# Mixer inputs of a two-layer decoder: biases enter through TensorE, ScalarE reads PSUM, sequences run in pairs

## The edit

- Each bias is split into three bf16 parts by VectorE at the start, the parts go through a small DRAM tensor and come back as three rows of a bf16 tile that is zero elsewhere. Each projection gets a third matmul with a tile of ones, so the bias is in PSUM.
- ScalarE reads PSUM directly: Sigmoid for r; a copy and a Sigmoid for g; Square for k and v. GpSimd multiplies g's Sigmoid by the copy, in place of Silu.
- VectorE scales k and v from PSUM in two instructions of 128x512, in place of one of 128x1024 from SBUF. The order of the projections is r, g, k, v.
- Sequences start in pairs, every 8 rounds. The small vectors are loaded through ScalarE's queue.

```diff
     def vector(V, b, z, i):
...
-        for n in range(2):
-            mixture(V, z, i, n)
-            yield
-        for n in range(4):
-            biased_out(V, z, i, n)
-            if n < 2:
-                mixture(V, z, i, n + 2)
-            yield
-            if n < 3:
-                yield
-        kv = z.out[:, 1:3, :, :].rearrange("p a t c -> p (a t c)")
-        V.wait_ge(*z.biased.at(i, 3))
-        V.tensor_tensor(z.sq[:, :], kv, kv, ALU.mult).then_inc(*z.own.up())
+        for m in range(4):
+            mixture(V, z, i, m)
+            yield
+        yield
+        yield
+        yield
+        V.wait_ge(*z.squared.at(i))
+        V.tensor_reduce(flat(z.n2[:, :, :]), z.sq[:, :].rearrange("p (n d) -> p n d", d=D), AX.X, ALU.add).then_inc(*z.own.up())
...
-        V.tensor_tensor(z.res[:, 1:3, :, :].rearrange("p a t c -> p (a t c)").rearrange("p (n d) -> p n d", d=D),
-                        kv.rearrange("p (n d) -> p n d", d=D), rep(z.n2[:, :], 2, D), ALU.mult).then_inc(z.scaled.sem, 1)
+        for n in range(2):
+            V.tensor_tensor(z.res[:, 1 + n, :, :].rearrange("p t (h d) -> p (t h) d", d=D),
+                            bank[z.banks[n]][:, :].rearrange("p (n d) -> p n d", d=D), rep(z.n2[:, n, :], 2, D), ALU.mult
+                            ).then_inc(z.scaled.sem, 1)
         yield
 
     def scalar(A, b, z, i):
...
-        A.activation(z.res[:, 0, :, :], z.out[:, 0, :, :], ACT.Sigmoid).then_inc(z.squashed.sem, 1)
-        for _ in range(6):
-            yield
-        A.wait_ge(*z.biased.at(i))
-        A.activation(z.res[:, 3, :, :], z.out[:, 3, :, :], ACT.Silu).then_inc(z.squashed.sem, 1)
-        yield
+        A.activation(z.res[:, 0, :, :], two(bank[z.banks[0]][:, :]), ACT.Sigmoid).then_inc(z.squashed.sem, 1)
+        yield
+        A.wait_ge(*z.projected.at(i, 2))
+        if i:
+            A.wait_ge(*z.gated.at(i - 1))
+        A.copy(flat(z.gate_in[:, :, :]), bank[z.banks[1]][:, :]).then_inc(z.squashed.sem, 1)
+        A.activation(z.res[:, 3, :, :], two(bank[z.banks[1]][:, :]), ACT.Sigmoid).then_inc(z.squashed.sem, 1)
+        yield
+        for n in range(2):
+            A.wait_ge(*z.projected.at(i, 3 + n))
+            A.activation(z.sq[:, n * NT * C:(n + 1) * NT * C], bank[z.banks[n]][:, :], ACT.Square).then_inc(z.squared.sem, 1)
+            yield
         yield
         yield
         A.wait_ge(*z.summed.at(i))
...
     def tensor(T_, b, z, i):
         yield from z.norm.others()
         T_.wait_ge(*z.norm.normed.at(i))
+        if i:
+            T_.wait_ge(*z.scaled.at(i - 1))
         turn(T_, bank[z.banks[0]], z.h, chip.ident, z.turned.sem)
         yield
         yield
         yield
...
+        yield
+        for m, n in enumerate(ORDER):
+            T_.wait_ge(*z.mixed.at(i, m + 1))
+            if b == 0 and m == 0:
+                T_.wait_ge(*weights.at(0))
+                T_.wait_ge(*parts_in.at(0))
+            if m > 1:
+                T_.wait_ge(*z.squashed.at(i, 2 * m - 3))
             for t in range(NT):
...
+                lhsT = [z.mix[:, n, kt, t * P:(t + 1) * P] for kt in range(KC)] + [ones[:, :]]
+                last = project(T_, bank[z.banks[m % 2]], lhsT, [w[:, n, kt, :] for kt in range(KC)] + [biases[:, n, :]], col=t * C)
+            last.then_inc(z.projected.sem, 1)
+            yield
+            if m == 1:
+                yield
 
     def gpsimd(G, b, z, i):
         yield from z.norm.gpsimd(G, i)
+        for _ in range(8):
+            yield
+        G.wait_ge(*z.squashed.at(i))
+        G.tensor_tensor(flat(z.res[:, 3, :, :]), flat(z.res[:, 3, :, :]), flat(z.gate_in[:, :, :]), ALU.mult).then_inc(z.gated.sem, 1)
+        yield
 
     def all_of(program, engine):
-        rounds([program(engine, b, st.slots[b % 4], b // 4) for b in range(B)], [SPAN * (b // 4) + b % 4 for b in range(B)])
+        rounds([program(engine, b, st.slots[b % 4], b // 4) for b in range(B)], [SPAN // 2 * (b // 2) + b % 2 for b in range(B)])
...
+    def load_biases(S):
+        S.wait_ge(*parted.at(0))
+        S.dma_start(dr["bias_parts"].rearrange("s (n p k) -> p s n k", n=4, p=P), parts[:, :, :, :]).then_inc(parts_out.sem, DMA)
+        S.wait_ge(*parts_out.at(0))
+        S.wait_ge(*cleared.at(0))
+        S.dma_start(biases[0:3, :, :].rearrange("s n c -> s (n c)"), dr["bias_parts"]).then_inc(parts_in.sem, DMA)
```

More of the change, by code:

```diff
@@ L292, in mixer_inputs @@
     nc, io, dr, bank = chip.nc, chip.io, chip.dr, chip.bank
+    NAMES, ORDER = "rkvg", (0, 3, 1, 2)
     st = Stage(nc, "mi", 4)
-    w, bias = st.sb("w", [P, 4, KC, C]), st.sb("bias", [P, 4, C])
+    w = st.sb("w", [P, 4, KC, C])
+    bias, left = st.sb("bias", [P, 4, KC]), st.sb("bias_left", [P, 2, 4, KC])
+    parts, biases, ones = st.sb("bias_parts", [P, 3, 4, KC], BF16), st.sb("biases", [P, 4, C], BF16), st.sb("ones", [P, P], BF16)
     mixw, unmix = st.sb("mixw", [P, 4, KC]), st.sb("unmix", [P, 4, KC])
-    weights, unmixed = st.mark("weights_loaded", 12 * DMA), st.mark("unmixed")
+    weights, unmixed = st.mark("weights_loaded", 4 * DMA), st.mark("unmixed")
+    vectors, cleared = st.mark("vectors_loaded", 8 * DMA), st.mark("biases_cleared", 2)
+    split, parts_out, parts_in = st.steps("bias_split"), st.mark("bias_parts_out", DMA), st.mark("bias_parts_in", DMA)
+    parted = st.mark("bias_parted")
     for z in st.slots:
@@ L300, in mixer_inputs @@
         z.tmp, z.mix = z.sb("tmp", [P, 4, KC, T]), z.sb("mix", [P, 4, KC, T])
-        z.out, z.res = z.sb("out", [P, 4, NT, C]), z.sb("res", [P, 4, NT, C])
-        z.sq, z.n2 = z.sb("sq", [P, 2 * NT * C]), z.sb("n2", [P, 2 * NT * H])
+        z.res = z.sb("res", [P, 4, NT, C])
+        z.gate_in = z.sb("gate_in", [P, NT, C])
+        z.sq, z.n2 = z.sb("sq", [P, 2 * NT * C]), z.sb("n2", [P, 2, NT * H])
         z.norm = PowerNorm(z, chip.powers)
@@ L307, in mixer_inputs @@
         z.shifted, z.mixed = z.mark("shifted", 4), z.mark("mixed", 4)
[L308 to L311, removed]
+        z.projected, z.squashed, z.squared = z.mark("projected", 4), z.mark("squashed", 3), z.mark("squared", 2)
+        z.summed, z.rooted, z.scaled = z.mark("summed"), z.mark("rooted"), z.mark("scaled", 2)
+        z.gated, z.own = z.mark("gated"), z.steps("vector")
     def load(S, b):
@@ L316, in sync @@
     def sync(S, b, z, i):
-        for _ in range(8):
+        for _ in range(6):
             yield
@@ L323, in sync, with mixture @@
             yield
+        S.wait_ge(*z.squashed.at(i, 1))
+        S.wait_ge(*z.gated.at(i))
         S.wait_ge(*z.scaled.at(i))
-        S.wait_ge(*z.squashed.at(i))
-        for n, c in enumerate("rkvg"):
+        for n, c in enumerate(NAMES):
             S.dma_start(rows(dr[c][b]), z.res[:, n, :, :]).then_inc(z.stored.sem, DMA)
         yield
-    def mixture(V, z, i, n):
-        V.wait_ge(*z.shifted.at(i, n + 1))
+    def mixture(V, z, i, m):
+        n = ORDER[m]
+        V.wait_ge(*z.shifted.at(i, m + 1))
         for kt in range(KC):
[L333 to L342, removed]
+            last = V.scalar_tensor_tensor(z.mix[:, n, kt, :], z.hT[:, kt, 1:T + 1], mixw[:, n, kt:kt + 1],
+                                          z.tmp[:, n, kt, :], ALU.mult, ALU.add)
+        last.then_inc(z.mixed.sem, 1)
     def vector(V, b, z, i):
@@ L353, in vector @@
         yield
-        for n in range(2):
-            mixture(V, z, i, n)
+        for m in range(4):
+            mixture(V, z, i, m)
             yield
-        for n in range(4):
-            biased_out(V, z, i, n)
-            if n < 2:
-                mixture(V, z, i, n + 2)
-            yield
-            if n < 3:
-                yield
-        kv = z.out[:, 1:3, :, :].rearrange("p a t c -> p (a t c)")
-        V.wait_ge(*z.biased.at(i, 3))
-        V.tensor_tensor(z.sq[:, :], kv, kv, ALU.mult).then_inc(*z.own.up())
+        yield
[3 more added lines that the diff above has]
+        V.tensor_reduce(flat(z.n2[:, :, :]), z.sq[:, :].rearrange("p (n d) -> p n d", d=D), AX.X, ALU.add).then_inc(*z.own.up())
         yield
         V.wait_ge(*z.own.now())
-        V.tensor_reduce(z.n2[:, :], z.sq[:, :].rearrange("p (n d) -> p n d", d=D), AX.X, ALU.add).then_inc(*z.own.up())
-        yield
-        V.wait_ge(*z.own.now())
-        V.tensor_scalar(z.n2[:, :], z.n2[:, :], 1e-24, None, ALU.max).then_inc(z.summed.sem, 1)
+        V.tensor_scalar(flat(z.n2[:, :, :]), flat(z.n2[:, :, :]), 1e-24, None, ALU.max).then_inc(z.summed.sem, 1)
         yield
         V.wait_ge(*z.rooted.at(i))
-        V.reciprocal(z.n2[:, :], z.n2[:, :]).then_inc(*z.own.up())
+        V.reciprocal(flat(z.n2[:, :, :]), flat(z.n2[:, :, :])).then_inc(*z.own.up())
         yield
@@ L379, in vector, with shift @@
             V.wait_ge(*z.stored.at(i - 1))
-        V.tensor_tensor(z.res[:, 1:3, :, :].rearrange("p a t c -> p (a t c)").rearrange("p (n d) -> p n d", d=D),
-                        kv.rearrange("p (n d) -> p n d", d=D), rep(z.n2[:, :], 2, D), ALU.mult).then_inc(z.scaled.sem, 1)
+        for n in range(2):
```

(86 more changed lines are left out.)

## The computation

```python
h = layernorm(x)
h_shift = concat([zeros, h[:, :-1]], axis=1)
for c in "rkvg":                       # four mixtures, four 256x256 projections
    x_c = h * time_mix_c + h_shift * (1 - time_mix_c)
    y_c = x_c @ W_c.T + b_c
r = sigmoid(y_r)
k = y_k / max(norm of y_k over 16 channels, 1e-12)   # 16 heads of 16 channels
v = y_v / max(norm of y_v over 16 channels, 1e-12)
g = silu(y_g)
...   # scan over r, k, v; gate by g; attention, experts, state-space scan, attention, product keys
```

## The kernel as it stood

| | us |
|---|---|
| median of 3 runs | 6775.92 (6769.09 to 6778.87) |
| the profiled execution, its own time | 6773.77 |
| its span in the trace | 6772.0 |

### One profiled run, no edit

How to read it: one execution, slowest core, us unless ns; L and a number is a source line. 1 busy time by engine, 2 the same in 40 slices (tenths; PEclk the granted TensorE clock), 3 DMA queues, 4 the chain that set the end, 5 groups by cost and what they waited for, 6 DMA issues and landing times. The chain is left out here.

```text
span 6772.0 us, 179689 instructions
## 1 busy us (share of the span) xinstructions
PE 5948.6 (88%) x76196; PEld 4334.4 (64%) x76196; DVE 5573.5 (82%) x10530; ACT 3565.2 (53%) x8004; POOL 3712.8 (55%) x1743
## 2 busy tenths in 40 slices
PE   6467666799998999999999999999788889999999
PEld 5466666577777755555555555555466568888888
DVE  8899998555557879999999999999766587878886
ACT  4455554333333468888888888888455512222221
POOL 1477776111111259999999999999522122222232
PEclk8778777899998999999999999999899999999999
DMA  2332221111102430221212122120121000000000
GB/s 84 87 77 71 54 51 42 48 48 34 49 14 81 142 95 24 67 50 40 49 35 60 30 60 43 41 49 30 51 86 52 29 30 10 8 8 8 8 8 7
DMA packets 389084, 315.14 MB, mean 47 GB/s; under 512 B 169620, under 2 KB 357015, under 8 KB 387767
## 3 DMA queue, kind: packets, MB, share of 16 engines
q1 hardware_dynamic: 385814, 303.37, 15.5%
q10 hardware_dynamic: 2464, 0.26, 0.0%
HBM read 195.51 MB, written 108.00 MB: 45 GB/s over the span
## 5 line engine op out<-in xcount | busy, mean ns | idle before, releaser
L2347 POOL TENSOR_TENSOR ss_ch<-ss_h,ss_c_all 128x2048 f32<-128x2048 f32 x511 | 2326.0, 4611 | 33.2 <-DVE ss_h L2376 23.3
L2376 DVE TENSOR_TENSOR_SCAN ss_h<-ss_decay,banks 128x1024 f32<-128x1024 f32 x1024 | 2256.4, 2267 | 63.9 <-PE banks L2263 63.1
L2263 PE MATMUL banks<-ss_diag,ss_dxT 128*32 128x256 f32 x32768 | 1970.5, 381 | 25.6 <-DVE ss_h L2376 17.1
L2263 PEld LDWEIGHTS banks<-ss_diag,ss_dxT 128*32 128x32 f32 x32768 | 1007.5, 110 | 808.7 <-DVE ss_h L2376 196.8
L2327 ACT ACTIVATE ss_decay<-ss_dt,ss_neg_a 128x510 f32<-128x510 f32 x2048 | 1363.1, 714 | 253.2 <-DVE ss_h L2376 247.2
L2715 POOL TENSOR_TENSOR pk_blockhot<-pk_onehot,pk_parts 128x2048 bf16<-128x2048 bf16 x96 | 345.5, 3627 | 931.4 <-DVE pk_parts L2941 931.4
L2318 ACT ACTIVATE ss_diag<-ident,ss_bT 128x128 f32<-128x128 f32 x2016 | 690.8, 392 | 184.2 <-PE banks L2263 184.2
L773 PE MATMUL banks<-ms_rprod,ident 128*128 128x128 f32 x2048 | 465.4, 399 | 325.6 <-POOL ms_rprod L897 314.9
L2270 PE MATMUL banks<-ss_ch,ss_stacked 128*32 128x256 f32 x8192 | 635.5, 382 | 45.0 <-POOL ss_ch L2347 40.0
L773 PEld LDWEIGHTS banks<-ms_rprod,ident 128*128 128x128 f32 x2048 | 431.5, 257 | 353.1 <-POOL ms_rprod L897 274.7
L1006 POOL TENSOR_SCALAR l_ln_mv<-l_ln_mv 128x2 f32<-128x2 f32 x64 | 15.1, 236 | 987.0 <-DVE l_ln_mv L1001 987.0
(11 more groups left out here) (322 smaller groups left out, 9971.4 us busy)
## 6 DMA issues: line engine op xcount, KB each, us to landing
ss_dt<-keep_dt SPq DMA_DIRECT2D x256, 128.0 KB, 4.0
ss_c_all<-keep_cn SPq DMA_DIRECT2D x512, 64.0 KB, 2.1
keep_v<-ms_cx_values SPq DMA_DIRECT2D x32, 512.0 KB, 2.8
l_va<-keep_v SPq DMA_DIRECT2D x32, 512.0 KB, 4.3
l_kf<-keep_k SPq DMA_DIRECT2D x32, 256.0 KB, 3.2
keep_x<-l_x SPq DMA_DIRECT2D x32, 256.0 KB, 2.1
keep_xc<-si_xc SPq DMA_DIRECT2D x16, 512.0 KB, 3.3
keep_zs<-si_zs SPq DMA_DIRECT2D x16, 512.0 KB, 4.5
```

Of the source, the lines that this page charges most:

```text
L2263: m = T_.matmul(inp[u % 2][s * CB:(s + 1) * CB, g, :, t * P:(t + 1) * P], inputs[i % 2][0][:, g, t, u * CB:(u + 1) * CB], diag[slot][:, g, ...
L2347: G_.tensor_tensor(ch[u // 2 % 4][:, :, :, :, :].rearrange("p j g n t -> p j (g n t)"), h[u // 2 % 4][:, :, :, :, :].rearrange("p j g n t ...
L2376: V.tensor_tensor_scan(whole(h[u // 2 % 4][:, u % 2, :, :, :]), whole(decay[u % 4]), whole(inp[u % 2]), 0.0, ALU.mult, ALU.add).then_inc(s ...
```

## Timing with the edit

The edit hardly moved the run time (-0.29%).

The changed kernel takes 6755.41 us (median of 8 runs, 6751.56 to 6760.00), the kernel before 6775.07 us (8 runs, 6769.09 to 6781.95). The ratio is 0.9971, with a 95% interval of 0.9962 to 0.9980: 19.7 us less.

The account below looks back on a forecast made before the run. VectorE bounded the first stage before; after, TensorE is busiest, with a hole each pair. Savings of 26 us over eight pairs and 2 at the start, less 7 for waits, take 21 off 6775.9: 6755 us, 6738 to 6768 (8 in 10).

Parts of the forecast that it names:

- VectorE as the bound: First stage before the change: VectorE busy 46.6 of 52 us, TensorE 34.5, so VectorE bounds the stage.
- the term that the forecast put at 26 us: First stage: 22.7 us per pair against 25.9, over eight pairs 26 us saved.
- The start, forecast 2 us earlier: Start of the first stage: perhaps 2 us gained, broadcast bias loads gone but the bias split added.
- The period, forecast 22.7 us a pair: First stage: time per pair of sequences falls from 25.9 to 22.7 us, TensorE busiest and idle once a pair.
- a hole of 4 us: TensorE idle about 4 us between pairs, during the hT copy, two reductions of the old pair and the first mixture.
- 19 us of work on TensorE: First stage, per pair: TensorE's 17.2 us plus half of at most 3.6 us for bias matmuls, making it busiest.
- The bias matmuls: TensorE, per pair: 16 short bias matmuls add at most 3.6 us, by estimate half of it.
- VectorE, forecast at 15.7 us of work a pair: First stage: VectorE's 23.3 us per pair less 5.5 (bias adds) and 2.4 (squarings), plus 0.3 (PSUM scaling).
- ScalarE, forecast at 16: First stage: ScalarE's work per pair rises from 12.8 to some 16 us.
- The 7 us for waits that had no place: Allowance of 7 us, set against the savings, for waits between engines that could not be placed.
- 3.2 us saved on the last pair: Last of the eight pairs counted in the 26 us saved, at 22.7 us per pair against 25.9.

## Looking back

### Why the prediction had the time right and its reason wrong

The forecast was 6755 us, the changed kernel takes 6755.4 us. The sum came out by errors that cancel, and the cause that it named is not the main one.

**The main cause is the start order.** With nothing changed in the kernel before but the order of starts (pairs every 8 rounds, in place of fours every 16) it took 6759.3 us for 6776.0, and its first stage ended at 212.1 us for 230.7: 18.6 of the 21.9 us that the whole change takes off that stage. In fours VectorE, the fullest engine, waited for TensorE for 20.5 us between 14 and 205 us of the trace: 10.4 us for the last projections of the four sequences, when its own order holds little but their bias adds, and 10.1 us for transposes. In pairs it waited 3.8 us and was busy 49.50 of 49.50 us in the middle of the stage. The forecast named VectorE as the bound, which is right, and took from that that only less work on VectorE could help. It left 5.4 idle us in every 52 unasked, and they held most of the gain. A part of these waits may be the clock's: the transposes waited for ran at a granted clock of 0.50, behind eight projection matmuls of 3.78 us, while in pairs the clock was 1.00. At the times that matmuls take at 1.00 (0.22 us each, and some 0.6 us for the transposes) I estimate that 2.2 of each 2.6 us would go, up to 9 of the 20.5 us. That the order of starts makes the gain is shown; by how much it does so through the clock stays open.

**Taking work off VectorE, the term that the forecast put at 26 us.** The forecast set this term against the change as a whole and never priced the pairs by themselves. With the moved work but the sequences started in fours, the kernel took 6775.7 us, the same as before: VectorE's busy time fell from 46.6 of 52 us to 32.6 of 49.6, and 67.5 us of waits for ScalarE (shifted rows, squares, roots) stood in the stage. Beside the pairs it is worth more: the stage ends at 208.8 us with it and at 212.1 us without it, 3.3 us. That is 10.7 us won (the stage ends at 201.4 us where the bias parts stay out of DRAM) less 7.3 us for the parts' trip through DRAM, the next point. By the starts of projections that is 5.5 us lost at the start, 5.1 us won over seven pairs (150.8 us for 155.9) and 3.7 us won behind the last pair's start. In device time the two kernels are 3.9 us apart (6755.4 and 6759.3 us), which their intervals against the kernel before don't separate; that the moved work helps here rests on the traces.

**The start, forecast 2 us earlier, came 5.4 us later.** The bias parts go to DRAM and back. The store of 6 KB, in runs of two bf16 values, took 11.2 us from issue to landing, while the weights of 256 KB each took 4.6 to 5.8 us. ScalarE waited for it with the first shift. Without the trip (and without biases) the first projection came at 20.98 us in place of 28.12, and the stage ended 7.3 us earlier; the kernel took 6746.9 us. Those 20.98 us are 1.8 us ahead of the 22.74 us of the kernel before, so the 2 us that the forecast counted were there, and the trip is the term that it left out. The page "DMA: Bandwidth & Descriptors" of the Trainium skill, section "Why small descriptors are slow (HBM only)", puts a fixed cost on every packet however few bytes it has. By that rule such a store costs by its pieces and not by its 6 KB. This trace fits that, with 11.2 us for 6 KB in 1536 pieces by the access pattern; no run changed the size of the pieces.

**The period, forecast 22.7 us a pair, is 21.5 us.** The forecast added a hole of 4 us to 19 us of work on TensorE, which is 23 and not 22.7. The TensorE term was too large: in the trace it is busy 17.8 us a pair (35.58 of 42.35 us for two). The 19 us were taken from busy time that held stretches at half the clock: in the changed kernel four float32 instructions and their bias matmul take 0.97 us at the full clock, so 16 such groups and the transposes are some 16.5 us a pair. The bias matmuls themselves cost about 0.11 us each, as estimated. VectorE, forecast at 15.7 us of work a pair, was busy 18.2 (36.30 of 42.35 us for two), part of it the slower normalization below; ScalarE, forecast at 16, was busy 14.8. Over seven pairs the period is 8.1 us better than forecast, which pays for the 7.4 us missed at the start.

**The hole of 4 us ahead of each pair's first projection.** The forecast had TensorE idle there while, behind the last transpose, VectorE copies hT, reduces the old pair's squares twice and forms the mixture. That chain is in the trace, 2.9 to 3.3 us long, with one reduction of 1.21 us in it and not two. What failed is its price: the period is not TensorE's work plus this hole. With the next pair's transposes moved between the projections of this one, 2.85 us of idle time stayed at the same place, now behind a reduction that waited for the old pair's last squares, and a pair took 23.2 us. With that reduction moved behind the first mixture as well, the idle time ahead of the first projection was gone; TensorE stood still for 4.00 us ahead of the pair's fourth projection, because VectorE waited 5.00 us for a root on ScalarE, and a pair again took 23.2 us. In both kernels TensorE was also busy longer, 19.4 and 19.1 us a pair for 17.8, at a mean granted clock of 0.89 and 0.88 for 0.96, which no run holds apart from the new waits. VectorE is busy 86% of the time, TensorE 84% and ScalarE 70%. That a ring of waits between the fixed orders of three engines sets the 21.5 us is argued from this and not shown; which order would shorten it stays open.

**The 7 us for waits that had no place.** No run supports that figure as a term of its own. The forecast also counted 3.2 us saved on the last pair, and behind that pair's start the stage took 3.5 us more: 6.7 us missed, which happens to be near the 7 us. With the 7.4 us missed at the start and the 8.1 us won on the period, the errors cancel to 1 us. That is luck.

**What was not forecast and didn't matter.** GpSimd's multiply of g by its sigmoid slowed VectorE's normalization of x from 417 to 740 ns, 10.5 us in all. With GpSimd multiplying 2 columns in place of 512 it took 407 ns again, and the stage still ended at 209.4 us, for 208.8: this time lay in VectorE's idle stretches.

### What to carry to other kernels

- Where the fullest engine is idle for a tenth of a steady stage, ask first what it waits for in that stretch. If several sequences reach the same step together, starting them in smaller groups can give more than taking work off the engine, and it is one line to try; test it apart from the other changes.
- Work that moves to another engine brings a wait each way. In a fixed order with little slack the waits can eat nearly all of it, as they did here in fours (14 us less VectorE work per four sequences, 2.3 us gained).
- The idle time ahead of one instruction is not what closing it will give. Here the wait turned up three projections later, and the period got longer.
- A small tensor stored to DRAM in pieces of a few bytes can take longer than a 256 KB load. Look at the time from issue to landing of such a DMA, and keep it out of the queue of an engine that the first step needs.

### What the runs showed of the hardware that was not expected

VectorE's normalization of x (one tensor input in SBUF, two scalars per partition) is held up while a GpSimd multiply between SBUF tiles runs. In the changed kernel four of them (1.5 us when alone, one is 0.41) took 3.31 us while two multiplies ran for 2.54 us (start us, us, engine, line, operation):

```profile
169.40 3.31 DVE L247 TENSOR_SCALAR mi_h<-mi_x,mi_ln_mv 128x256 f32<-128x256 f32 x4
...
170.03 2.54 POOL L449 TENSOR_TENSOR mi_res<-mi_res,mi_gate_in 128x512 f32<-128x512 f32 x2
```

The longest single one took 1365 ns. The page "SBUF — State Buffer" of the Trainium skill, section "Who interferes with whom", says that a `tensor_scalar` of VectorE in a two-port mode and a GpSimd instruction exclude each other for a whole instruction. The trace fits this, though it doesn't show the mode: one normalization was lengthened by up to 0.95 us, and none was over 0.42 us where the multiply was left out or fell elsewhere (the kernels in fours and with the early transpose).

TensorE's clock after a hole is not given by the hole's length. Windows of the changed kernel, from the first projection of a pair on, after holes of 3.28 and 3.22 us:

```profile
50.24:55.90 5.66, 5.66 (x14) 4.07 (x15) 4.68 (x12) 5.62 (x13) 0.00 (x0) 0.50 0.00 0
...
115.64:121.30 5.66, 5.40 (x26) 4.15 (x27) 4.62 (x12) 5.62 (x13) 0.00 (x0) 1.00 0.00 0
```

In the first the granted clock is 0.50 (1.2 GHz) and TensorE gets through 14 matmuls, in the second 1.00 (2.4 GHz) and 26. The pairs that began there took 22.6 and 20.8 us, so by these two pairs the low level cost at most 1.8 us. In the second TensorE waited for mixtures between its projections. The kernel with the pairs alone had a granted clock of 1.00 from 74.5 to 124 us with TensorE busy 34.89 of 49.50 us; the kernel before, with TensorE busy 34.48 of 52 us, had 0.80.
